# Weight pieces of 2048, a root by Ln and Exp, and four steps on GpSimd in a cross-attention and ternary FFN kernel

**Trace summary.** One profiled execution on the slowest core, in us unless ns is written; L12 is line 12 of the kernel. 1 busy time (PEld: TensorE's weight loads), 2 busy tenths in 40 slices (PEclk: granted clock), 3 DMA queues, 4 the chain that ended last, 5 costly groups with the idle time before them and its releaser, 6 DMA issues.

```text
span 175.8 us, 2756 instructions; the slowest of 8 cores (174.0 to 175.8 us)
## 1 busy us (share of the span) xinstructions
PE 167.1 (95%) x1002; PEld 133.2 (76%) x1002; DVE 142.0 (81%) x315; ACT 137.7 (78%) x223; POOL 0.9 (1%) x7
## 2 busy tenths in 40 slices
PE   7699999989999999999999999988999999989993
PEld 2488878879988999999888779978766556556572
DVE  0460799869999999789499978999898899999941
ACT  3442968889897999797979988997999998994320
POOL 2000000000000000000000000000000000000000
PEclk9999999999999999999999999999999999999999
DMA  5899999994001277960005999000000000186052
GB/s 117 231 297 295 335 356 324 300 246 154 0 0 23 96 242 177 270 209 4 0 0 150 280 296 323 17 2 4 0 0 0 4 0 0 26 167 122 0 152 61
DMA packets 13853, 23.19 MB, mean 132 GB/s; under 512 B 6384, under 2 KB 6864, under 8 KB 13840
## 3 DMA queue, kind: packets, MB, share of 16 engines
q1 hardware_dynamic: 13840, 23.02, 45.2%
HBM read 20.72 MB, written 0.92 MB: 123 GB/s over the span
## 4 chain that ended last, share of the span: by engine, by line
PE 82%; ACT 7%; DVE 5%; DMA 2%; issue 2%; SPq 0%; DVEq 0%
PE slot L1044 28%; PE slot L1182 11%; PE slot L1107 8%; PE slot L1152 4%; PE slot L1141 3%; PE slot L1160 3%; PE slot L1147 3%; PE slot L1142 3%; DMA kv_raw<-in_kvT 2%; PE slot L1161 2%; PE slot L1164 2%; PE slot L1174 2%; PE slot L1169 2%; PE slot L1170 2%; PE slot L1130 2%
## 5 line engine op out<-in xcount | busy, mean ns | idle before, releaser
L686 ACT ACTIVATE unused<-arrived 128x1024 int8<-128x1024 f32 x24 | 25.3, 1053 | 0.7 <-DMA arrived<-in_wffn 0.2
L1182 PE MATMUL slot<-gate_cut,xqT 128*112 128x512 bf16 x64 | 24.3, 380 | 0.0
L1182 PE MATMUL slot<-up_cut,xqT 128*112 128x512 bf16 x64 | 24.3, 379 | 0.0
L754 ACT ACTIVATE probs<-slot,negmax 112x750 f32<-112x750 f32 x16 | 14.1, 884 | 3.9 <-DVE negmax L1001 3.7
L1044 PE MATMUL slot<-kv_hi,wK_lo 128*128 128x512 f32 (+1 forms) x48 | 16.6, 348 | 0.0
L1044 PE MATMUL slot<-kv_lo,wK_hi 128*128 128x512 f32 (+1 forms) x48 | 16.3, 343 | 0.0
L1014 DVE TENSOR_TENSOR turned_lo<-slot,turned_hi 125x672 fp32r<-125x672 f32 (+1 forms) x20 | 15.7, 805 | 0.6 <-ACT turned_hi L759 0.6
L1107 PE MATMUL slot<-arrived,hqT 128*112 128x512 bf16 (+2 forms) x80 | 14.2, 337 | 0.9 <-ACT arrived L743 0.5
L1001 DVE TENSOR_REDUCE negmax<-slot 112x1 f32<-112x750 f32 x16 | 14.7, 928 | 0.3
L1044 PE MATMUL slot<-wV_hi,kv_lo 128*125 128x512 f32 x36 | 14.6, 405 | 0.0
L1044 PE MATMUL slot<-wV_lo,kv_hi 128*125 128x512 f32 x36 | 14.2, 394 | 0.0
(11 more groups left out here) (131 smaller groups left out, 422.3 us busy)
## 6 DMA issues: line engine op xcount, KB each, us to landing
arrived<-in_wffn SPq DMA_DIRECT2D x24, 512.0 KB, 8.0
kv_raw<-in_kvT SPq DMA_DIRECT2D x5, 375.0 KB, 7.8
wQ_raw<-in_wqT SPq DMA_DIRECT2D x1, 1024.0 KB, 13.1
wO_raw<-in_woT SPq DMA_DIRECT2D x1, 1024.0 KB, 16.3
xln<-in_x SPq DMA_DIRECT2D x2, 448.0 KB, 10.9
x<-in_x SPq DMA_DIRECT2D x2, 448.0 KB, 14.3
wK_raw<-in_wkT SPq DMA_DIRECT2D x3, 256.0 KB, 5.4
wV_raw<-in_wvT SPq DMA_DIRECT2D x1, 768.0 KB, 10.9
```

What stands on the lines that cost most here:

```text
L686: nc.scalar.activation(unused[:], arrived[:, p, :], ACT.Abs, accum_out=sums[:, m, p:p + 1])\
L754: nc.scalar.activation(probs[:, u[2] % 2, u[3], :], psum[slot][0:QR, WIDE], ACT.Exp, bias=negmax[:, i:i + 1], accum_out=rowsum[:, i:i + 1] ...
L1182: last = nc.tensor.matmul(u[0:QR, n * BANK:n * BANK + D], xqT[:, b, k, :], side[:, k, a[0] * D:(a[0] + 1) * D], start=k == 0, stop=k == KD ...
```

**Starting point.**

| | before |
|---|---|
| median of 3 runs | 178.25 us (177.39 to 180.52) |
| profiled execution, its own time | 177.55 us |
| its span | 175.8 us |
| TensorE busy | 167.1 us (95%) |
| TensorE weight loads, overlapped | 133.2 us (76%) |
| VectorE busy | 142.0 us (81%) |
| ScalarE busy | 137.7 us (78%) |
| GpSimd busy | 0.9 us (1%) |

**Reference program.**

```python
def xattn(q, kv, Wq, Wk, Wv, Wo, bo):        # q 224x512, kv 750x384, 4 heads of 128
    qp, kp, vp = q @ Wq.T, kv @ Wk.T, kv @ Wv.T
    attn = softmax(heads(qp) @ heads(kp).T * 128 ** -0.5)
    return merge(attn @ heads(vp)) @ Wo.T + bo

def act_quant(x):                             # per row, 8 bits
    scale = 127.0 / clip(max(abs(x)), 1e-5)
    return clip(round(x * scale), -128, 127) / scale

def weight_quant(w):                          # ternary, one scale per matrix
    scale = 1.0 / clip(mean(abs(w)), 1e-5)
    return clip(round(w * scale), -1, 1) / scale

def ffn(x):                                   # 512 -> 2048 -> 512
    g, u = (act_quant(x) @ weight_quant(w).T for w in (w_gate, w_up))
    h = square(relu(g)) * u
    return act_quant(h) @ weight_quant(w_down).T

x = x + xattn(layernorm(x), ctx_768, Wq, Wk, Wv, Wo, bo)
x = x + ffn(layernorm(x))
```

**Modification.** The FFN weights come in 12 pieces of 2048 elements per partition instead of 24 of 1024, and gate and up are laid out by halves of the output. The reciprocal root of the norms starts from Ln and Exp on ScalarE and takes one Newton round on VectorE instead of an integer guess and three rounds. GpSimd subtracts the low half of the third block of Wv and of two blocks of the second context, and adds the bias to the second batch entry. The first keys take their high products of each block first, the first values all their products with the high weights first; the second context block is loaded and rounded in two parts, and Wv in three. There are 11 warm-up matmuls instead of 8, on a tile that VectorE sets. `SEQ` and `PLAN` are ordered anew.

```diff
-GUESS = 1597463007.0
-NEWTON = 3
+NEWTON = 1
-WARM_UP = 8
+WARM_UP = 11
+HALVED = (0, 1)
-PIECE = 1024
+PIECE = 2048
...
 # PLAN, ScalarE: sums, rounds and cuts of the weights (GATE and UP likewise)
-        ("PV", 1, 3): [("round", DOWN, 0)],
-        ("XQ", 1): [("round", DOWN, 7)],
-        ("G", 1, 0): [
-            ("round", DOWN, 3), ("round", DOWN, 4), ("cut", DOWN, 0), ("cut", DOWN, 4), ("round", DOWN, 5),
-            ("cut", UP, 1), ("cut", DOWN, 5)],
-        ("G", 1, 1): [("cut", GATE, 5)],
-        ("G", 1, 2): [("cut", DOWN, 6)],
-        ("G", 2, 0): [("cut", DOWN, 7)],
-        ("G", 3, 2): [("cut", DOWN, 3)],
+        ("PV", 1, 3): [("round", DOWN, 2)],
+        ("XQ", 1): [("round", DOWN, 1)],
+        ("G", 0, 2): [("cut", DOWN, 1), ("cut", DOWN, 3), ("guess", LN2[1])],
...
-GPSIMD_STEPS = []
+GPSIMD_STEPS = [
+    ("low", "V", 2), ("low", "kv", 0), ("low", "kv", 1), ("bias", 1)]
...
+            nc.scalar.preload_act_table_set("natural_log_exp_and_others")
...
+            def guess(n):
+
+                if n == 0:
+                    act.wait_ge(eps_set, 1)
+                act.wait_ge(meanvar_done, QT * n + QT)
+                nc.scalar.activation(logvar[:, n, :], meanvar[:, n, :, 1], ACT.Ln, bias=eps[:]).then_inc(log_done, 1)
+                act.wait_ge(log_done, n + 1)
+                nc.scalar.activation(rstd[:, n, :], logvar[:, n, :], ACT.Exp, scale=-0.5).then_inc(guess_done, 1)
...
-            def guess(n):
-
-                dve.wait_ge(meanvar_done, QT * n + QT)
-                link(nc.vector.tensor_scalar(vare[:, n, :], meanvar[:, n, :, 1], LN_EPS, None, ALU.add))
-                link(nc.vector.tensor_scalar(half[:, n, :].bitcast(int32), vare[:, n, :].bitcast(int32), 1, None,
-                                             ALU.arith_shift_right))
-                nc.vector.tensor_scalar(minus_half_var[:, n, :], vare[:, n, :], -0.5, None, ALU.mult)
-                nc.vector.tensor_scalar(rstd[:, n, :].bitcast(int32), half[:, n, :].bitcast(int32), -1.0, GUESS,
-                                        ALU.mult, ALU.add).then_inc(guess_done, 1)
...
+            def first_keys():
...
+                for k in range(KC):
+                    pe.wait_ge(wk_hi_done, k + 1)
+                    for first, n in KEYS:
+                        if first == 0 and k in HALVED:
+                            pe.wait_ge(kv_first_hi_done, k + 1)
+                        else:
+                            pe.wait_ge(kv_hi_done, k + 1)
+                        for h_ in range(H):
+                            nc.tensor.matmul(to(h_, first, n), w(w_hi, k, h_), kv_hi[:, k, first:first + n],
+                                             start=k == 0, stop=False)
+                    pe.wait_ge(wk_lo_done, k + 1)
+                    # then low weights by high context, then high weights by low context
...
-                    wait_cut([(m, p) for m in (GATE, UP) for p in range(half, PIECES, 2)])
+                    wait_cut([(m, p) for m in (GATE, UP) for p in range(half * PIECES // 2, (half + 1) * PIECES // 2)])
...
-            keys(psum, 0, range(H))
+            first_keys()
```

More of the change, by code:

```diff
@@ L135 @@
         ("K", 0, 0): [("high", "V", 0), ("high", "V", 1)],
[L136 to L163, removed]
@@ L172 @@
-        ("G", 1, 1): [("cut", GATE, 5)],
-        ("G", 1, 2): [("cut", DOWN, 6)],
-        ("G", 2, 0): [("cut", DOWN, 7)],
-        ("G", 2, 3): [("quantise", 0, 0)],
-        ("G", 3, 0): [("quantise", 1, 0)],
-        ("G", 3, 1): [("quantise", 1, 2), ("quantise", 1, 3), ("quantise", 1, 1)],
-        ("G", 3, 2): [("cut", DOWN, 3)],
+        ("K", 0, 3): [("high", "V", 2)],
+        ("V", 0, 0): [("guess", LN1[0]), ("high", "Q", 0)],
+        ("V", 0, 1): [("high", "Q", 1), ("high", "Q", 2), ("high", "Q", 3), ("high", "O", 0)],
@@ new lines @@
+        ("V", 0, 2): [("sum", GATE, 0)],
+        ("Q", 0, 0): [("high", "O", 1), ("high", "O", 2)],
+        ("S", 0, 0, 0): [("high", "O", 3), ("sum", GATE, 1)],
+        ("S", 0, 2, 0): [("kv", 1, 0), ("normalise", 0, 1, 1), ("kv", 1, 1)],
+        ("S", 0, 2, 1): [("kv", 1, 2)],
+        ("K", 1, 0): [("guess", LN1[1]), ("sum", GATE, 2)],
+        ("PV", 0, 1): [("sum", GATE, 3)],
+        ("Q", 1, 0): [("normalise", 0, 2, 0)],
+        ("Q", 1, 1): [("normalise", 0, 3, 0)],
+        ("T", 0, 2, 1): [("round", GATE, 3)],
@@ new lines @@
+        ("S", 1, 0, 0): [("sum", UP, 0)],
+        ("K", 1, 3): [("sum", UP, 1)],
+        ("PV", 0, 3): [("sum", UP, 2)],
+        ("S", 1, 1, 0): [("sum", UP, 3)],
+        ("S", 1, 1, 1): [("round", UP, 0)],
+        ("S", 1, 2, 0): [("round", UP, 2)],
+        ("V", 1, 1): [("sum", DOWN, 0)],
+        ("S", 1, 2, 1): [("sum", DOWN, 1)],
+        ("PV", 1, 0): [("sum", DOWN, 2), ("normalise", 1, 2, 1), ("guess", LN2[0])],
+        ("S", 1, 3, 0): [("sum", DOWN, 3)],
+        ("PV", 1, 2): [("normalise", 1, 3, 1), ("normalise", 1, 3, 0)],
@@ L179 @@
+        ("PV", 1, 3): [("round", DOWN, 2)],
+        ("XQ", 1): [("round", DOWN, 1)],
+        ("G", 0, 2): [("cut", DOWN, 1), ("cut", DOWN, 3), ("guess", LN2[1])],
+        ("G", 2, 2): [("quantise", 0, 0)],
+        ("G", 2, 3): [("quantise", 0, 3)],
+        ("G", 3, 0): [("quantise", 1, 1), ("quantise", 1, 2)],
+        ("G", 3, 1): [("quantise", 1, 3)],
         ("G", 3, 3): [("quantise", 2, 2)],
-        ("D", 3): [("quantise", 3, 1), ("quantise", 3, 0), ("convert", 3, 1)]},
+        ("D", 3): [("quantise", 2, 0), ("quantise", 2, 1), ("quantise", 3, 1), ("convert", 3, 1)]},
@@ L195 @@
[L195 to L206, removed]
[5 rows of a table removed]
[L212 to L222, removed]
-        ("T", 1, 2, 0): [("inverse", 1, 3, 1)],
-        ("PV", 1, 2): [("rows", 0)],
-        ("PV", 1, 3): [("cut", UP, 4), ("cut", UP, 7), ("bias", 1), ("round", DOWN, 1)],
@@ L226 @@
[L226 to L234, removed]
@@ L243 @@
-GPSIMD_STEPS = []
+        ("K", 0, 1): [("low", "V", 0), ("low", "V", 1), ("stats", LN1[0], 0), ("stats", LN1[0], 1)],
+        ("K", 0, 3): [("low", "Q", 0), ("newton", LN1[0])],
+        ("V", 0, 0): [("apply", 0, 0), ("apply", 0, 1)],
+        ("V", 0, 1): [("low", "Q", 3)],
+        ("XT", 0, 0): [("low", "Q", 2)],
+        ("V", 0, 2): [("low", "Q", 1)],
+        ("S", 0, 0, 0): [("low", "O", 0)],
+        ("S", 0, 1, 1): [("inverse", 0, 0, 0)],
+        ("Q", 0, 1): [
+            ("low", "O", 3), ("inverse", 0, 0, 1), ("normalise", 0, 0, 0), ("inverse", 0, 1, 0),
+            ("normalise", 0, 0, 1), ("inverse", 0, 1, 1), ("normalise", 0, 1, 0)],
@@ new lines @@
+        ("PV", 0, 0): [("stats", LN1[1], 0), ("inverse", 0, 2, 0)],
+        ("T", 0, 1, 0): [("low", "kv", 2), ("stats", LN1[1], 1)],
+        ("T", 0, 1, 1): [("low", "O", 2), ("inverse", 0, 2, 1), ("newton", LN1[1]), ("apply", 1, 0)],
+        ("K", 1, 1): [("apply", 1, 1)],
+        ("PV", 0, 1): [("low", "O", 1)],
+        ("WS", 0): [("normalise", 0, 2, 1)],
+        ("Q", 1, 0): [("inverse", 0, 3, 0), ("round", GATE, 0), ("round", GATE, 1)],
+        ("Q", 1, 1): [("round", GATE, 2)],
+        ("K", 1, 2): [("inverse", 0, 3, 1), ("normalise", 0, 3, 1)],
@@ new lines @@
+        ("PV", 0, 2): [("inverse", 1, 0, 0), ("normalise", 1, 0, 0), ("cut", GATE, 0)],
+        ("O", 0, 0): [("bias", 0), ("inverse", 1, 0, 1)],
+        ("S", 1, 2, 0): [("inverse", 1, 1, 0), ("round", UP, 1), ("stats", LN2[0], 0), ("normalise", 1, 0, 1)],
+        ("V", 1, 0): [
+            ("cut", GATE, 3), ("cut", UP, 0), ("inverse", 1, 1, 1), ("round", UP, 3), ("cut", UP, 3),
+            ("cut", GATE, 1)],
+        ("V", 1, 1): [("normalise", 1, 1, 0)],
+        ("V", 1, 2): [
+            ("inverse", 1, 2, 0), ("normalise", 1, 2, 0), ("normalise", 1, 1, 1), ("centre", 0, 0), ("cut", UP, 1)],
@@ new lines @@
+        ("PV", 1, 0): [("inverse", 1, 2, 1), ("stats", LN2[0], 1), ("centre", 0, 1)],
+        ("PV", 1, 1): [("inverse", 1, 3, 0), ("newton", LN2[0])],
+        ("T", 1, 2, 0): [("inverse", 1, 3, 1)],
+        ("WS", 2): [("rows", 0)],
+        ("G", 0, 0): [("round", DOWN, 0), ("cut", UP, 2), ("round", DOWN, 3), ("cut", DOWN, 2)],
+        ("G", 0, 1): [("cut", DOWN, 0)],
+        ("O", 1, 0): [("cut", GATE, 2)],
+        ("O", 1, 1): [("stats", LN2[1], 0), ("centre", 1, 0)],
+        ("G", 0, 2): [("stats", LN2[1], 1), ("centre", 1, 1), ("newton", LN2[1])],
@@ new lines @@
+        ("G", 1, 0): [("rows", 1)],
+        ("G", 1, 1): [("peak", 0, 0, 2)],
+        ("G", 1, 2): [("peak", 1, 0, 2)],
+        ("G", 1, 3): [("peak", 0, 2, 2)],
+        ("G", 2, 0): [("scale", 0), ("peak", 1, 2, 2)],
+        ("G", 2, 1): [("scale", 1), ("quantise", 0, 1), ("quantise", 0, 2)],
+        ("G", 2, 2): [("peak", 2, 0, 2)],
+        ("G", 3, 0): [("quantise", 1, 0), ("peak", 2, 2, 2), ("convert", 0), ("scale", 2)],
+        ("G", 3, 1): [("quantise", 2, 3)],
+        ("G", 3, 3): [("convert", 1), ("peak", 3, 2, 1)],
@@ L246, in steps @@
```

(162 more changed lines are left out.)

31 lines of the change are left out of this document (2 added, 29 removed), and 27 rows, old and new, of tables (PLAN, SEQ).

**Estimate beforehand.** TensorE was taken to bound the kernel, busy 167.1 of 175.8 us. Gains of 1.7 (start), 1.5 (named waits) and 1.3 us (hidden stalls) sum to 4.5 us; predicted 173.7 us, range 170.5 to 177.4.

**After the run.** The kernel now needs 10.7% more time.

| | before | after |
|---|---|---|
| executions beside each other | 179.38 us median (177.39 to 198.54, 4) | 196.78 us median (196.34 to 197.13, 4) |
| ratio, 95% interval | | 1.107 (1.100 to 1.114), slower |
| profiled execution: its time, its span | 177.55, 175.8 us | 196.82, 195.0 us |
| mean granted clock of TensorE, by core | 0.999 to 1.000 | 0.841 to 0.846 |
| TensorE busy | 167.1 us (95%) | 189.3 us (97%) |

The number cannot be read without one fact: in an execution of either kernel some pairs of neighbouring cores can have TensorE's clock cut to 0.81 for most of the span, which makes the slowest core some 20 us later, and the ratio sets executions of the changed kernel with such a cut against executions of the kernel before without one.

What follows compares the result with a forecast made beforehand.

Steps and rivals of the forecast that it cites:

- The way to a slower kernel that the prediction named: Coarse pieces and slow GpSimd subtractions arrive late or hold VectorE up, so TensorE waits anew: 181 us; slower given 0.08.
- The gain it counted on, 4.5 us: Whole kernel: start 1.7, named TensorE waits 1.5 and hidden stalls 1.3 us, summed to 4.5 us.
- The start: First keys: eleven warm-up matmuls fill the 1.4 us pause, high products first, halved loads; 1.7 us gained.
- The half-rate stretch: Between 6.3 and about 10.4 us TensorE's work took twice its time, a loss of 2 us.
- TensorE's waits seen in the profile: Later waits for turned probabilities (1.4 us), issue (0.7) and last down-weight cut (0.5); about 1.5 us removed.
- short stalls hidden in its busy time: Between 105 and 123 us, behind modelled matmul ends, where waits chain through VectorE and ScalarE; may give 1.3 us.
- the 0.7 us of issue: One of TensorE's later named waits, 0.7 us, among those of which about 1.5 us should go.
- The relief of the other engines: Weight sums about 4 us less of 29.9, ScalarE cutting 8 us less, VectorE some 5 us net less.

**Why the prediction was wrong.**

**The main cause.** The changed kernel took 196.8 us instead of the 173.7 us forecast because TensorE's clock was cut near the start on at least three of the four pairs of cores in every execution. That makes 10 of 10 executions and 35 of 40 pairs, against 11 of 33 executions and 11 of 116 pairs (one or two at a time) for the kernel before. In the profiles the granted clock falls to 0.81 of 2.4 GHz, neither of the engine's two levels of 1.2 and 2.4 GHz, between 10 and 14 us, and is back at 1.0 only at 172 to 175 us. Cores that kept their clock in an execution where others lost it had spans of 172.4 and 172.5 us beside 194.0 to 194.6 us: 22 us for the clock alone. The loss hangs on the start: with no warm-up matmuls the same kernel kept its clock in 12 of 12 executions and took 176.9 us instead of 196.8 us. With the whole start of the kernel before put back, and pieces, root, GpSimd steps and later order as changed, 4 of 24 pairs lost it. Either half of the new start put back alone (8 warm-up matmuls instead of 11, or the old order of the first keys) brought the loss down to 5 and 3 of 20 pairs. It is the two together that make it near certain.

The Trainium skill, "TensorE: Matmul & The Clock Gate", in the section "Seeing it yourself", describes such a cut: a peak-current limiter that takes a die to 13/16 of the clock within 5 to 20 us after a third core begins dense matmuls. The level and the onset agree with these traces (0.81, at 10 to 14 us). The rest does not, and the measurement decides: cores 2 and 3 kept their clock while the other two of their die lost it, the clock returned at 172 to 175 us while the matmuls went on, and without warm-up eight busy cores kept it in 12 executions. That current is the cause is the word of the Trainium skill; no run here measures it.

**The step that failed: the clock was held fixed, and the new start was priced as pure gain.** The prediction summed TensorE's work at the clock that the profile of before had shown, 1.0 everywhere. It counted 1.7 us gained for eleven warm-up matmuls that bridge a pause and a denser order of the first keys, and put the cost of that start at nothing; it cost 22 us. That TensorE bounds the kernel was right, and for that very reason the clock was the most expensive quantity in the sum. The three times of the kernel before that were known then lay between 177.4 and 180.5 us; a fourth execution of the kernel before, timed beside the changed one, took 198.5 us. One profile at full clock doesn't tell how near the kernel is to losing it. The way to a slower kernel that the prediction named, coarse pieces and GpSimd's slow subtractions arriving late (181 us), did not happen: TensorE has no wait for either, though GpSimd takes 1.8 us for a context block, against 0.93 us on VectorE.

**The gain it counted on, 4.5 us, is there at full clock, but smaller.** The median span of the eight cores was 175.5 us before, and 172.5 us on two cores of the changed kernel that kept the clock: 3.0 us. Over all cores at full clock in every listed execution it is 175.2 against 172.4 us (ten cores of the changed kernel), 2.8 us. Only five of the ten executions have such cores, so this is the smallest sample here. By parts:

- The start, 1.7 us predicted. With the old start put back into the changed kernel the median span at full clock was 173.6 us, so the new start gives about 1.1 us. The half-rate stretch did end sooner, by 7.8 us instead of about 10.4 us, and the first keys began at 5.5 instead of 6.3 us; why that gave 1.1 us and not 1.7 is not shown.
- TensorE's waits seen in the profile, and short stalls hidden in its busy time, 1.5 and 1.3 us predicted. The rest of the change gives 175.5 - 173.6 = 1.9 us. With the old start put back, TensorE's waits on the slowest core were 4.5 us in all, against 5.7 us before, and the 0.7 us of issue stayed. That leaves 1.9 - 1.2 = 0.7 us for hidden stalls, about half of the guess. These are differences of single profiles, each uncertain by some tenths.
- The relief of the other engines came about as counted: the sums of the weights took 25.3 + 4.6 us before and 22.9 + 2.3 us after, ScalarE's cuts 12.4 and 3.7 us. In a profile of the changed kernel at full clock (with the old order of the first keys) ScalarE was 10.2 us less busy than before, for about 12 counted, and VectorE 5.7 us, for 5 counted. Of these 16 us no more than 1.9 us shortened the kernel.

**Why a clock at 0.81 cost 22 us and not 31.** Over about 162 us a clock of 0.81 takes away 162 x 0.19 = 31 us of TensorE's work, but the span grew by 22 us. So some 9 us of TensorE's modelled busy time in that stretch did not get longer with the clock, an estimate by subtraction. The traces agree: eight key matmuls started 1.59 us apart instead of 1.36 (1.17 times), and from the first query matmul to the first gate matmul one core took 98.4 us, against 85.7 us on the same core of the kernel without warm-up at full clock (1.15 times), where the clock alone would make 1.23. Only the gate stage came close to it (0.26 us between matmuls instead of 0.215, 1.21 times). TensorE's waits after are 2.8 us in all and the chain of work that ended last is 96% TensorE, against 82% before. Which part of the 9 us is stalls and which is a fixed cost of each matmul was not taken apart.

**What stays open.** Why two changes that each do little by themselves do so much together is not known. Eleven warm-up matmuls in the kernel before gave 11 of 40 lost pairs against its own 11 of 116, which points, weakly, to the warm-up helping the loss there too. In the profiles of the eight runs, both cores of each of the 10 pairs that lost the clock ran at full rate without a stop from 8 to 12 us; of the 22 pairs that kept it, 21 had a core at half rate or standing still in that stretch. That is a pattern seen afterwards and not a rule that was tested. One kept pair (cores 4 and 5 with 8 warm-up matmuls) goes against it, and in the kernel without warm-up both cores of each pair run unbroken at full rate from about 11 us on, without harm. A start later in time with the same steep onset was not tried, and the variants rest on 5 to 12 executions each.

**What to carry to other kernels.**

Where TensorE bounds an eight-core kernel, its granted clock belongs in the forecast, and a change that makes the first 10 us denser on all cores can cost more than everything it saves: here 22 us against 3. Count executions, and the cores that lost the clock in each, instead of trusting one profile, and compare spans only between cores of equal clock. A gentler start was the better bargain: no warm-up gave up about 1.4 us at full clock (173.9 against 172.5 us median span) and kept the clock in 12 of 12 executions. It is then only 0.6% faster than the kernel before at full clock (176.9 us, ratio 0.994), but none of its 12 executions fell to the cut clock.

**What the hardware showed that was not expected.**

- The clock is lost and kept by pairs of cores (0 and 1, 2 and 3, 4 and 5, 6 and 7), in all 77 executions whose cores are listed. In one execution cores 2, 3, 6 and 7 had 0.843 to 0.844 and cores 0, 1, 4 and 5 had 0.999 to 1.000.
- The loss came between 10 and 14 us in every profile that has it, and the clock returned some 160 us later, though TensorE's load did not change there: it was 5.00 of 5 us busy on both sides of the return.
- A core whose clock was not cut to 0.81 in the first 14 us was spared to the end in every profile here, with TensorE busy for 94 to 96% of the span.
- The granted clock in the profile does not show the half rate at the start: in the kernel without warm-up it reads 1.00 from 6 to 10 us while a core starts 8 and 10 matmuls in 2 us, against 14 later.
- A pause can cost the clock too. In the kernel before with 11 warm-up matmuls, one core stood still for most of 10 to 12 us, got the half clock (1.2 GHz) for a few microseconds, and ended at 176.9 us beside 174.1 us for its neighbour.
